# Six transformer layers on one core: the softmax tail re-cut into token halves, the denominators turned through TensorE, the residual added by an identity matmul, and the schedule re-spaced

### What is the reference?

```python
x = x + 0.5 * ffn(layernorm(x))                  # int4 kernel + LoRA, 128 -> 128
h = layernorm(x) + pos_encoding                  # x: [2, 1024, 128] float32
for layer in range(6):                           # 16 heads of 8
    q, k, v = h @ wq + bq, h @ wk + bk, h @ wv + bv
    scores = (q @ k.T) * 8**-0.5 * smask         # smask[i, j] = (i & j) == 0; masked scores are 0, not -inf
    a = softmax(scores)                          # so masked keys keep a weight exp(0 - max)
    h = ln(h + (a @ v) @ wo + bo) * g1 + be1
    h = ln(h + gelu(h @ w1 + b1) @ w2 + b2) * g2 + be2
x = x + ln(h) * g + b
x = x + 0.5 * ffn(layernorm(x))
```

### Which lines change?

- The denominators of a sequence are brought token-major by 8 matmuls with a selector (`compact_sums`), inverted from PSUM on DVE, copied out to 8 columns a head by two DVE copies, and turned back by 8 PE transposes in two banks (`expand`); DVE multiplies the numerators by those banks. The 9 DMAs and ACT's bias pass go (the value bias goes through a matmul into the bias row once per layer).
- The residual enters the output projection and the second MLP matmul as one identity matmul per 128 tokens (`carry`) from `ht`, the transposed layer norm result, which holds gain and bias already. GpSimd's residual bias and affine passes go, but for one affine of each sequence at the very end.
- Statistics, norms and transposes go by halves of 4 tiles; the norm of the second half is on ACT.
- DVE adds the masked keys' part for the last set's denominators and numerators, which GpSimd did.
- Places: the MLP from set 1, chunk 10 to set 0, chunk 11; the projections from set 2, chunk 9 to set 1, chunk 5; the first pass of sets 0 and 1 of the next layer over 28 places from (2, 2) instead of 12 from (3, 0); that of sets 2 and 3 over 23 places from (0, 6) instead of 31 from 1. BUFS 6 to 9, LAG 3 to 4, 6 end places instead of 4.

```diff
-BUFS = 6
+BUFS = 9
-LAG = 3
+LAG = 4
-MLP_AT = FLOW.index((1, 10))
+AT_MLP = (0, 11)
+MLP_AT = FLOW.index(AT_MLP)
-FLOW += [("end", i) for i in range(4)]
+FLOW += [("end", i) for i in range(LAG + 2)]
-AT_INVERSE, AT_RATIO, AT_BIAS, AT_OUTPUT, AT_STATS_1 = (0, 5), (0, 10), (0, 11), (0, 12), (0, 13)
-AT_NORM_1, AT_TURN_1 = (1, 3), (1, 7)
-AT_MLP_2, AT_STATS_2, AT_NORM_2, AT_TURN_2 = (1, 10), (2, 1), (2, 5), (2, 7)
-AT_PROJECT, AT_EM, AT_MASKED = (2, 9), (2, 4), (2, 2)
-AT_VALUES, AT_PLACE_0, AT_PLACE_1, AT_PLACE_2 = (2, 13), (3, 2), (0, 4), (1, 0)
-START_0 = (3, 0)
-AT_WEIGH_C, AT_COUNT, AT_ADD_DEN, AT_ADD_NUM = (2, 7), (2, 11), (3, 11), (3, 14)
+AT_COMPACT, AT_EXPAND, AT_OUTPUT = (0, 0), (0, 3), (0, 6)
+AT_MLP_2 = (0, 11)
+AT_PROJECT, AT_QUERIES, AT_KEYS = (1, 5), (1, 6), (1, 8)
+AT_MASKED, AT_EM, AT_WEIGH_C = (2, 5), (2, 8), (2, 11)
+AT_VALUES, AT_PLACE_0, AT_PLACE_1, AT_PLACE_2 = (3, 5), (3, 7), (0, 5), (1, 4)
+AT_ADD_DEN, AT_ADD_NUM = (3, 14), (3, 14)
+START_1, STEPS_1 = (0, 6), 23
+START_0, STEPS_0 = (2, 2), 28
+STATS_LAG, NORM_LAG, TURNED_LAG = 1, 2, 1
+NORM_ON_ACT = (False, True)
...
-            places[1, c] = 1 + 30 * c // 22
+            places[1, c] = at(START_1) + STEPS_1 * c // MAX_CHUNKS
-            places[0, c] = at(START_0) + c // 2
+            places[0, c] = at(START_0) + STEPS_0 * c // MAX_CHUNKS
...
-            uses[at(AT_MLP_2) + i].append(("f2", i))
+            uses[at(AT_MLP_2) + i // 2].append(("f2", i))
...
-                    sp.dma_start(inverse[:], den[0:P:HD, :]).then_inc(S.inverse_in, 16)
-                    for d in range(HD):
-                        sp.dma_start(den[d:P:HD, :], inverse[:]).then_inc(S.inverse_out, 16)
...
+                def compact_sums():
...
+                    for t in range(TB):
+                        mm = pe.matmul(bank[:, t * NH:(t + 1) * NH], den[:, t * P:(t + 1) * P], first_of_head,
+                                       start=True, stop=True)
+                def expand(g):
...
+                    for i in range(4):
+                        mm = pe.transpose(bank[:, i * P:(i + 1) * P], rspread[:, 4 * g + i, :], ident_sb[:])
+                def carry(bank, t, first):
+                    pe.matmul(bank[:, t % 4 * P:(t % 4 + 1) * P], ht[:, (tb * TB + t) * P:][:, 0:P], ident_sb[:],
+                              start=first, stop=False, skip_group_check=True)
...
+                    carry(bank, t, i == 0)
+                    mm = pe.matmul(bank[:, i * P:(i + 1) * P], num[:, tb, t * P:(t + 1) * P], wo_sb[:],
+                                   start=False, stop=True, skip_group_check=True)
...
-                def residual_bias():
-                    done(pool.tensor_tensor(hb, hb, rows_sb[:, 0:1, :].to_broadcast([P, TB, D]), ALU.add))
-                def affine(k):
-                    done(pool.tensor_tensor(hb, xn[:], rows_sb[:, 2 + 2 * k:3 + 2 * k, :].to_broadcast([P, TB, D]), ALU.mult))
-                    done(pool.tensor_tensor(hb, hb, rows_sb[:, 3 + 2 * k:4 + 2 * k, :].to_broadcast([P, TB, D]), ALU.add))
...
+                    if u == SETS - 1:
+                        dve.tensor_tensor(den[r, :], sums[64:96, :], em[r, :], ALU.add).then_inc(S.den_last, 1)
+                    if u == SETS - 1:
+                        dve.tensor_tensor(num[r, cur, :], num[r, cur, :], csum[r, :], ALU.add).then_inc(S.num_last, 1)
...
                 def invert():
+                    dve.reciprocal(rden[:].rearrange("p t h -> p (t h)"), W.bank(key)[:, 0:P]).then_inc(W.free(key), 1)
+                    for g in range(2):
+                        t = slice(4 * g, 4 * g + 4)
+                        dve.tensor_copy(rspread[:, t, :].rearrange("p t (h d) -> p t h d", h=NH),
+                                        rden[:, t, :].unsqueeze(3).to_broadcast([P, 4, NH, HD])).then_inc(S.spread, 1)
+                def ratio(g):
+                    dve.tensor_tensor(att, W.bank(key), att, ALU.mult).then_inc(W.free(key), 1)
```

More of the change, by code:

```diff
@@ L126 @@
 FLOW = [(s, c) for s in range(SETS) for c in range(CHUNKS)]
-MLP_AT = FLOW.index((1, 10))
+AT_MLP = (0, 11)
+MLP_AT = FLOW.index(AT_MLP)
 FLOW[MLP_AT:MLP_AT] = [("f1", i) for i in range(2 * HC)]
 END_AT = len(FLOW)
-FLOW += [("end", i) for i in range(4)]
+FLOW += [("end", i) for i in range(LAG + 2)]
 MARK = 33
-AT_INVERSE, AT_RATIO, AT_BIAS, AT_OUTPUT, AT_STATS_1 = (0, 5), (0, 10), (0, 11), (0, 12), (0, 13)
-AT_NORM_1, AT_TURN_1 = (1, 3), (1, 7)
-AT_MLP_2, AT_STATS_2, AT_NORM_2, AT_TURN_2 = (1, 10), (2, 1), (2, 5), (2, 7)
-AT_PROJECT, AT_EM, AT_MASKED = (2, 9), (2, 4), (2, 2)
-AT_VALUES, AT_PLACE_0, AT_PLACE_1, AT_PLACE_2 = (2, 13), (3, 2), (0, 4), (1, 0)
-START_0 = (3, 0)
-AT_WEIGH_C, AT_COUNT, AT_ADD_DEN, AT_ADD_NUM = (2, 7), (2, 11), (3, 11), (3, 14)
+AT_COMPACT, AT_EXPAND, AT_OUTPUT = (0, 0), (0, 3), (0, 6)
[6 more added lines that the diff above has]
+START_0, STEPS_0 = (2, 2), 28
 NEGATE_LAG, TURN_LAG, ROWS_LAG = 1, 2, 3
+STATS_LAG, NORM_LAG, TURNED_LAG = 1, 2, 1
+NORM_ON_ACT = (False, True)
 def at(place):
     return FLOW.index(place)
+STATS = {(k, g): at(place) + g * gap + STATS_LAG + k for k, place, gap in ((0, AT_OUTPUT, 1), (1, AT_MLP_2, 2)) for g in range(2)}
+NORM = {x: i + NORM_LAG for x, i in STATS.items()}
+TURN = {x: i + TURNED_LAG for x, i in NORM.items()}
 def maxima(cur, nxt):
@@ L185, in work_uses @@
             uses[at(AT_OUTPUT) + i // 4].append(("o", i))
-            uses[at(AT_MLP_2) + i].append(("f2", i))
+            uses[at(AT_MLP_2) + i // 2].append(("f2", i))
+        uses[at(AT_COMPACT)].append(("r", 0))
         for g in range(2):
-            uses[at(AT_TURN_1) + g].append(("t1", g))
-            uses[at(AT_TURN_2) + g].append(("t2", g))
+            uses[at(AT_EXPAND) + g].append(("x", g))
+            for k in range(2):
+                uses[TURN[k, g]].append((f"t{k + 1}", g))
     for g in range(2):
@@ L332, in __init__ @@
                 self.em_ready = sem("em_ready" + tag)
-                self.den_ready = sem("den_ready" + tag)
-                self.att_ready = sem("att_ready" + tag)
-                self.xn_ready = sem("xn_ready" + tag)
+                self.xn_ready = tuple(sem(f"xn_ready{i}" + tag) for i in range(2))
                 self.rstd_ready = sem("rstd_ready" + tag)
@@ L341, in __init__ @@
                 self.f1_ready = sem("f1_ready" + tag)
-                self.ratio_ready = sem("ratio_ready" + tag)
                 self.v_ready = sem("v_ready" + tag)
[L344 to L348, removed]
+                self.den_sum, self.num_sum = sem("den_sum" + tag), sem("num_sum" + tag)
+                self.den_last, self.num_last = sem("den_last" + tag), sem("num_last" + tag)
+                self.inverted, self.spread = sem("inverted" + tag), sem("spread" + tag)
+                self.c_weighed, self.counted = sem("c_weighed" + tag), sem("counted" + tag)
                 self.work_free = tuple(sem(f"work_free{i}" + tag) for i in range(2))
@@ L857, in run @@
                             masked_sums(k)
+                        if use == "r":
+                            compact_sums()
+                        if use == "x":
+                            expand(k)
                         if use == "o":
@@ L966, in take_sums @@
                     act.copy(num[r, cur, :], sums[32:64, :]).then_inc(S.num_low, 1)
-                    act.copy(den[r, :], sums[64:96, :]).then_inc(S.den_evac, 1)
+                    if u == 0 and tb is not None:
+                        W.filled(act, ("r", 0))
+                    if u < SETS - 1:
+                        act.copy(den[r, :], sums[64:96, :]).then_inc(S.den_evac, 1)
                 def turned_max(s):
@@ L993, in turned, with norm @@
                     act.sem_inc(W.free(key), 1)
[L996 to L1001, removed]
+                def norm(k, g):
+                    act.wait_ge(S.rstd_ready, 2 * k + g + 1)
+                    for t in range(4 * g, 4 * g + 4):
+                        ins = act.activation(xn[:, t, :], h[:, tb * TB + t, :], ACT.Identity,
+                                             bias=minus_mean[:, tb, t:t + 1], scale=rstd[:, tb, t:t + 1])
+                    ins.then_inc(S.xn_ready[g], 1)
                 def gelu(i):
@@ L1053, in run @@
                     if tb is not None:
[L1054 to L1059, removed]
+                        for k, g in NORM:
+                            if i == NORM[k, g] and NORM_ON_ACT[g]:
+                                norm(k, g)
+                            if i == TURN[k, g]:
+                                turned(k + 1, g)
                     if nxt is not None:
@@ new lines, in count_masked, with add_den, add_num @@
+                    pool.wait_ge(S.counted, 1)
+                def add_den():
+                    pool.wait_ge(S.den_evac, SETS - 1)
+                    pool.tensor_tensor(den[0:96, :], den[0:96, :], em[0:96, :], ALU.add).then_inc(S.den_sum, 1)
+                    pool.wait_ge(S.den_sum, 1)
+                def add_num():
```

(93 more changed lines are left out.)

109 lines of the change are left out of this document (57 added, 52 removed).

### Where does the old version spend its time?

One profiled execution on the slowest core, in us unless ns is written; L12 is line 12 of the kernel. 1 busy time (PEld: TensorE's weight loads), 2 busy tenths in 40 slices (PEclk: granted clock), 3 DMA queues, 4 the chain that ended last, 5 costly groups with the idle time before them and its releaser, 6 DMA issues.

```text
span 1831.1 us, 29544 instructions
## 1 busy us (share of the span) xinstructions
PE 1303.1 (71%) x10222; PEld 910.2 (50%) x10222; DVE 1348.7 (74%) x2513; ACT 959.0 (52%) x1677; POOL 630.0 (34%) x678
## 2 busy tenths in 40 slices
PE   3577787787777778678777768768758768868642
PEld 2254464465455456456455445446436445545532
DVE  6578768868867867876876786886876976876624
ACT  4256555555555655556556456546545555555521
POOL 5303234234233333333333343243333423413425
PEclk8678788788789788789789679779879778788765
DMA  2323302301401401411310320230330230330010
GB/s 58 88 56 65 91 6 50 80 1 43 111 5 27 100 8 23 111 24 23 83 30 16 89 54 6 63 67 6 83 70 5 61 69 6 83 69 1 1 39 23
DMA packets 77870, 86.70 MB, mean 47 GB/s; under 512 B 11960, under 2 KB 64712, under 8 KB 72844
## 3 DMA queue, kind: packets, MB, share of 16 engines
q1 hardware_dynamic: 77712, 84.65, 20.8%
HBM read 12.13 MB, written 2.10 MB: 8 GB/s over the span
## 4 chain that ended last, share of the span: by engine, by line
PE 37%; DVE 31%; issue 10%; ACT 10%; SPq 4%; DMA 4%; POOL 2%; DVEq 0%; ACTq 0%; POOLq 0%
DVE plo L1407 11%; PE sums L750 8%; DVE mx L1388 7%; PE work L838 5%; PE s L733 5%; PE s L829 4%; PE s L714 4%; SPq L585 3%; PE sums L744 3%; ACT probs L960 2%; DVE xn L1440 2%; PE work L811 2%; DVE hid L1361 2%; DMA den<-inverse 2%; DVE mx L1385 1%
## 5 line engine op out<-in xcount | busy, mean ns | idle before, releaser
L1407 DVE TENSOR_TENSOR plo<-probs 128x512 bf16<-128x512 f32 (+1 forms) x768 | 646.3, 853 | 219.9 <-ACT probs L960 199.0
L960 ACT ACTIVATE probs<-s 128x512 f32<-128x512 f32 (+1 forms) x768 | 436.8, 575 | 480.7 <-PE s L733 361.4
L1388 DVE TENSOR_REDUCE mx<-s 128x1 f32<-128x512 f32 (+3 forms) x600 | 336.5, 590 | 89.9 <-PE s L714 87.8
L733 PE MATMUL s<-qs,ks 128*128 128x128 f16 (+4 forms) x1584 | 337.4, 303 | 91.0 <-ACT probs L960 58.1
L714 PE MATMUL s<-km,xq 68*128 68x128 f16 (+5 forms) x1584 | 265.4, 286 | 187.5 <-DVE mx L1388 91.7
L750 PE MATMUL sums<-probs,vbh 128*96 128x128 bf16 (+4 forms) x2208 | 292.2, 247 | 8.8 <-DVE plo L1407 7.4
L714 PEld LDWEIGHTS s<-km,xq 68*128 68x128 f16 x1584 | 122.4, 121 | 346.1 <-DVE mx L1388 188.4
L750 PE MATMUL sums<-plo,vbh 128*96 128x128 bf16 (+4 forms) x2208 | 282.4, 243 | 0.0
L733 PEld LDWEIGHTS s<-qs,ks 128*128 128x128 f16 x1584 | 141.2, 109 | 179.3 <-ACT probs L960 84.1
L750 PEld LDWEIGHTS sums<-probs,vbh 128*96 128x96 bf16 x2208 | 203.1, 133 | 49.6 <-issue 26.7
L1113 POOL TENSOR_SCALAR minus_mean<-mv 128x8 f32<-128x8 f32 x32 | 11.8, 369 | 596.7 <-DVE mv L1270 596.4
(11 more groups left out here) (118 smaller groups left out, 1753.0 us busy)
## 6 DMA issues: line engine op xcount, KB each, us to landing
ks<-hid SPq DMA_DIRECT2D x96, 256.0 KB, 4.0
xq<-hid SPq DMA_DIRECT2D x48, 256.0 KB, 4.0
ks<-k4lo SPq DMA_DIRECT2D x48, 256.0 KB, 3.7
qs<-q_hl SPq DMA_DIRECT2D x144, 64.0 KB, 2.1
den<-inverse SPq DMA_DIRECT2D x96, 64.0 KB, 2.6
km<-xn SPq DMA_DIRECT2D x24, 128.0 KB, 4.6
w_sb<-in_w SPq DMA_DIRECT2D x12, 256.0 KB, 3.5
rows_sb<-in_rows SPq DMA_DIRECT2D x6, 384.0 KB, 3.9
```

The costliest lines, as they stand in the source:

```text
L733: mm = pe.matmul(dst if f == 0 else packed(dst, f, 5), ks[:, u, f, :, :].rearrange("p i j -> p (i j)"), rhs, start=True, stop=True)
L960: act.activation(probs[:, ph.buffer(n), 0:used], s2[:, c % 2, 0:used], ACT.Exp, scale=SCALE).then_inc(S.p_ready, 1)
L1388: ins = dve.tensor_reduce(mx[:, s, g:g + k], s1[:, c % 2, at:at + k * n].rearrange("p (k n) -> p k n", n=n), AX_X, ALU.max)
L1407: dve.tensor_tensor(plo[:, ph.buffer(n), 0:used], w, high, ALU.subtract).then_inc(S.lo_ready, 1)
```

### How fast was the old version?

| what | value |
|---|---|
| median of 3 runs | 1836.76 us |
| the profiled execution | 1833.03 us, its span 1831.1 us |
| PE busy, share of span | 1303.1 us, 71% |
| PE weight loads | 910.2 us, 50% |
| DVE busy | 1348.7 us, 74% |
| ACT busy | 959.0 us, 52% |
| POOL busy | 630.0 us, 34% |
| chain that ended last | PE 37%, DVE 31%, issue 10%, ACT 10%, SPq 4%, DMA 4% |

### Did it help?

Change in run time: -7.9%.

The kernel after took 1692.96 us, the median of four runs (1689.44 to 1697.62 us), against 1834.51 us for the kernel before beside it: a ratio of 0.9215, 95% interval 0.9185 to 0.9246. That is 142 us less; 85 us less had been forecast (1750 us). The profiled execution took 1689.44 us, its span is 1687.6 us.

A forecast was written before the change was run, and what follows sets the result against it. The prediction took DVE and PE together to bound a phase (108 and 105 of 140 us). Its terms, 7 + 4 - 4 = 7 to 8 us a phase over about 11.5 phases, gave 85 us less: 1750 us, likely 1685 to 1815 us.

The forecast's parts named there:

- GpSimd's passes stretch DVE: On DVE's subtractions: seven of eleven large GpSimd passes a phase go, which takes 8 us a phase off DVE.
- spreading the first passes, together with the DMA round trip that goes: DVE's 2.55 us wait before the ratio and part of set 3's handovers go: 4 us a phase less.
- the work added on PE costs 4 us a phase in the tail's stretch: Identity matmuls, transposes and selector matmuls take PE 8 to 9 us a phase; 4 us charged in the MLP stretch, rest hidden.
- The forecast way to the other side: Tail steps one or two places apart stall in-order engines 8 us a phase, PE's 8 us all exposed: 1855 us.

### Why the direction was right and the size was not

**The main cause.** The kernel went from 1834.5 to 1693.0 us, near the lower edge of the forecast range (1685 to 1815 us), whose value was 1750 us. No single part makes the 142 us; two do most of it. The first passes (the row maxima of the next scores) were crowded two to a place into the last set and are now spread evenly over two sets: with the old spacing alone put back, the kernel took 1777.6 us instead of 1693.0 us, 85 us more. Seven large GpSimd passes a phase are gone, which had held up DVE's subtractions: with idle passes of the same number and size put back alone, it took 1766.5 us, 73.5 us more. The two sum to more than the whole gain. They aren't independent: a crowded set 3 also lengthens the subtraction, beside the GpSimd passes that stayed (583.2 us with the old spacing, 547.7 us without). And work was added on PE that takes a part back.

**That GpSimd's passes stretch DVE, and that this is on the path: right, and nearly in its size.** The prediction took 8 us a phase off DVE for them. Putting them back into the kernel after cost 6.8 us a phase, and leaving six of seven out of the kernel before gained 59 us in all (1838.3 to 1779.6 us). The stretching falls on the subtraction, which reads two tensors of SBUF, and not on the reduction, which reads PSUM. These rows of the kernel before, GpSimd's first, then DVE's, show both:

```profile
666.04 2.51 POOL L1189 TENSOR_TENSOR h<-xn,rows_sb 128x1024 f32<-128x1024 f32 x1 [0.99 <-DVE xn L1440]
668.63 2.67 POOL L1190 TENSOR_TENSOR h<-h,rows_sb 128x1024 f32<-128x1024 f32 x1
```

```profile
669.03 0.74 DVE L1388 TENSOR_REDUCE mx<-s 128x1 f32<-128x256 f32 x2
669.69 2.16 DVE L1407 TENSOR_TENSOR plo<-probs 128x512 bf16<-128x512 f32 x1
```

The subtraction ends at 671.85 us, just after the pass does at 671.30 us; two reductions in the same pass took 0.74 us together. Over the whole kernel a reduction's mean was 593 ns in the kernel after and 594 ns with the idle passes put back. The Trainium skill, "SBUF — State Buffer", section "SBUF: two separate sides", calls the port pair that DVE and GpSimd share an "exclusive lock", "not a bandwidth split": a DVE operation with two SBUF inputs contends for it with a GpSimd operation that reads SBUF, and the one that starts first has it for the whole instruction. The trace agrees, with 2.16 us for a subtraction that takes 0.68 us alone and that ends 0.55 us after the pass.

**The step that failed: spreading the first passes, together with the DMA round trip that goes, was put at 4 us a phase, far too small.** It stood for 46 us. The spacing alone is worth 85 us: 6.3 us a phase, and 11.7 us in the first phase, which has no tail and which the prediction did not count. Three things had been left out. First, a crowded set 3 fills PE and DVE at once (24.13 and 23.18 of 29.88 us busy in one phase) while DVE has time to spare in the set ahead; spread, the work fits into that time (21.29 of 21.38 us busy in set 2, which is not longer for it). Second, in the crowded set 3 the GpSimd passes that stayed fall beside subtractions, which costs DVE 2.4 us a phase there. Third, PE is granted a higher clock when the work is spread. In the first phase the work is the same and only its order and depth differ; before, then after:

```profile
100.00:201.65 101.65, 82.78 (x724) 57.83 (x724) 82.36 (x136) 60.71 (x116) 15.77 (x21) 0.83 0.24 53
```

```profile
100.00:190.24 90.24, 72.17 (x726) 54.45 (x725) 81.44 (x138) 61.15 (x117) 18.06 (x22) 0.95 0.30 67
```

The same 725 matmuls kept PE busy 82.8 us at a mean granted clock of 0.83 and 72.2 us at 0.95; DVE's busy time hardly changed. The full level is 2.4 GHz, and in the crowded version more of the stretch passed at the lower level, 1.2 GHz. With the old spacing alone in the kernel after the first phase ends at 201.9 us, so the lag and the buffers alone don't shorten it. How much of the 11.4 us is the clock and how much the waits that go with it wasn't separated.

**That the work added on PE costs 4 us a phase in the tail's stretch: in part right, not settled in size.** The forecast charged the residual's 16 identity matmuls in full and took the rest as hidden. The additions are 12.0 us of busy time a phase and not 8 to 9, since each f32 matmul stands in the trace as two (128 records for 64 identity matmuls in four phases), and a transpose as one. The identity matmuls done a second time, four in a row, cost 28 us, 2.5 us a phase: less than the charge. In the old places the added work cost more: against the kernel before with six GpSimd passes left out, sets 0 and 1 took 7.4 us a phase longer (79.4 to 86.8 us) with PE busy 9.7 us more. What the selector matmuls and transposes cost alone wasn't tried. The tail's stretch as a whole did not get shorter (80.2 to 86.1 us for sets 0 and 1); it also holds the projections now, which stood in set 2.

**What the prediction did not see: the parts need each other.** The new way of computing in all the old places, with the old buffers and lag, took 1844.6 us against 1837.8 us before, though the GpSimd passes were gone. The rest of the new computing had taken that gain back in sets 0 and 1, where the tail meets the output projection and the MLP. Whether the added matmuls did it or the tail's narrow steps, which this run kept, isn't separated; PE's busy time speaks for the matmuls. Places, lag and buffers together brought 152 us from there (1844.6 to 1692.96 us): 85 us the first passes' spacing, which needs the projections to be early, since a first pass can start only after them, and 67 us the other moves together, the tail into set 0, the projections out of set 2 (31.1 to 21.5 us), the lag and the buffers. How these 67 us divide stays open; the number of buffers, tried alone in the kernel after, changed nothing (1692.72 us with 6). The DMA round trip wasn't tried alone either.

**The forecast way to the other side came only in part.** It was that the tail's steps, one or two places apart, make every engine wait, 8 us a phase, with all of PE's additions exposed, for 1855 us. That sum doesn't come out of its own terms: 11 us a phase gained, 8 us of waits and 8 us of PE make 5 us a phase more, about 58 us in 11.5 phases, or 1894 us. The waits did come: PE waits 73.9 us in all for norms ahead of their transposes, against 23.7 us before, some 4 us a phase more. But PE's 74.3 us of waits for the biased numerators, behind the DMA round trip, are gone, and only 19.6 us have come for the inverse's copies, so that on PE the waits that came and those that went about cancel.

### What carries over to other kernels?

When several engines walk one static list, cut the profile at events that recur in every stage, and compare busy time with length stage by stage: a stage that fills two engines next to one where DVE idles is worth more than the average shows. Here PE was also granted a higher clock when the work was spread (0.83 to 0.95 over the first phase). Count elementwise passes on GpSimd at the price that they put on DVE's two-input instructions (seven a phase cost 73.5 us here), not by GpSimd's own idle time, and look at which DVE instructions stand beside them. A cheaper way of computing may show no gain until the order of the work is changed with it, so try both halves before dropping either.

### What had not been expected of the hardware

- A GpSimd pass over 32 partitions of 1024 f32 took 2.35 us, about as long as those over 128 partitions (2.51 and 2.67 us for the two shown above). Taking part of the partitions saved little or nothing.
- 684 matmuls more went with 11 us less of PE's busy time, while the mean granted clock rose from 0.808 to 0.864.
- ACT waited 96 us in all for buffers before the change and not after it, but this was no part of the gain: with 6 buffers in the kernel after, 59.5 us of the wait came back, and the time stayed at 1692.7 us.
